# Second message layer's bias: from a small matrix product to ScalarE's copy out of PSUM

### Which function is being tuned?

```python
h = jax.nn.relu(msg_in @ msg_W1 + msg_b1)        # msg_in: x[src], x[dst], edge_attr
messages = h @ msg_W2 + msg_b2
aggregated = jax.ops.segment_sum(messages, dst, num_segments=x.shape[0])
upd_in = jnp.concatenate([x, aggregated], axis=-1)
u = jax.nn.relu(upd_in @ upd_W1 + upd_b1)
updated = u @ upd_W2 + upd_b2
return _layer_norm(x + updated, ln_gamma, ln_beta)
```

### What was edited?

A product in the setup folds msg_b2 into a column, m2_ub. In each block the three-row bias product goes, ScalarE copies the bank to a new tile bgT in SBUF and adds m2_ub on the way, and VectorE's scan reads bgT. TensorE may refill the bank once that copy is done.

```diff
+            more(dY_ps[1][:, 3 * D + 2:3 * D + 3], u1[:, 1, :], m2_b[:, :])
...
-                after(pe, b_agg, k.n)
-                first(bG_ps[:, 0:BL], m2u[:, :], bhT[:, :])
-                more(bG_ps[:, 0:BL], bias[:, 1, 0, :], ones3[:, :]).then_inc(b_g_ps, 1)
+                after(pe, b_gT, k.n)
+                first(bG_ps[:, 0:BL], m2u[:, :], bhT[:, :]).then_inc(b_g_ps, 1)
...
+            def b_copy_g(k):
+                if not k.within(0, NB):
+                    return
+                act.wait_ge(b_g_ps, k.n + 1)
+                after(act, b_agg, k.n)
+                act.activation(bgT[:, :], bG_ps[:, 0:BL], ACT.Identity, bias=m2_ub[:, 0:1]).then_inc(b_gT, 1)
...
             def phase3(k):
                 b_copy(k)
+                b_copy_g(k.back(1))
                 b_norm(k.back(4))
...
+            cp(m2_ub[:, :], dY_ps[1][:, 3 * D + 2:3 * D + 3])
...
-                dve.wait_ge(b_g_ps, k.n + 1)
+                dve.wait_ge(b_gT, k.n + 1)
...
-                scan(baT[k.slot][:, ::-1], next_b[k.slot][:, ::-1], bG_ps[:, BL - 1::-1], carry, ALU.mult, ALU.add).then_inc(b_agg, 1)
+                scan(baT[k.slot][:, ::-1], next_b[k.slot][:, ::-1], bgT[:, ::-1], carry, ALU.mult, ALU.add).then_inc(b_agg, 1)
```

More of the change, by code:

```diff
@@ L134, in build @@
         shift = sb("shift", [P, 1])
+        m2_ub = sb("m2_ub", [P, 1])
         u1_sb = sb("u1_sb", [P, 1])
@@ L269, in build @@
         bhT = sb("bhT", [P, BL])
+        bgT = sb("bgT", [P, BL])
         baT = [sb(f"baT{i}", [P, BL]) for i in range(2)]
@@ L341, in build @@
         b_u = sem("b_u")
+        b_gT = sem("b_gT")
         b_w, b_ss, b_sds, b_rss, b_r, b_stats, b_mvs, b_nm, b_o = (
```

### What did one profiled run look like?

One profiled execution on the slowest core, in us unless ns is written; L12 is line 12 of the kernel. 1 busy time (PEld: TensorE's weight loads), 2 busy tenths in 40 slices (PEclk: granted clock), 3 DMA queues, 4 the chain that ended last, 5 costly groups with the idle time before them and its releaser, 6 DMA issues. The chain is left out here.

```text
span 2699.1 us, 66067 instructions
## 1 busy us (share of the span) xinstructions
PE 2221.3 (82%) x14671; PEld 1694.5 (63%) x14671; DVE 2241.9 (83%) x9639; ACT 1843.5 (68%) x5943; POOL 1647.5 (61%) x1642
## 2 busy tenths in 40 slices
PE   0677767778778888758999999999999699999997
PEld 0555545556565655537777777777777477777775
DVE  7478887988887898967999999899999867778776
ACT  0377765666565777627888888888888755555554
POOL 3777604665555556544666666666666467777775
PEclk9889988999998999979999999999999899999998
DMA  1277765655555565664666666666666555555553
GB/s 29 80 262 271 272 245 172 212 191 199 200 196 190 191 208 193 195 127 138 200 201 211 210 210 206 204 212 210 211 208 206 168 141 148 145 147 146 145 141 80
DMA packets 336730, 493.98 MB, mean 183 GB/s; under 512 B 52893, under 2 KB 248470, under 8 KB 336654
## 3 DMA queue, kind: packets, MB, share of 16 engines
q1 hardware_dynamic: 282062, 391.88, 44.8%
q0 software_dynamic: 54592, 101.31, 14.2%
HBM read 262.65 MB, written 235.32 MB: 184 GB/s over the span
## 5 line engine op out<-in xcount | busy, mean ns | idle before, releaser
L624 POOL DMA_INDIRECT ya<-in_edge_attr,trec x216 | 209.4, 969 | 269.9 <-DMA ya_d<-ya 219.0
L1064 ACT ACTIVATE dx<-ds,zero,d_rs 128x128 f32<-128x128 f32 x784 | 330.9, 483 | 29.0 <-DMA x_nodes<-dx 28.2
L1102 ACT ACTIVATE junk<-bank,neg_off 128x256 bf16<-128x256 f32 (+1 forms) x416 | 217.5, 523 | 156.4 <-PE bank L713 155.6
L710 PE MATMUL bank<-ident,dx 128*128 128x128 f32 x1568 | 246.0, 293 | 93.1 <-DMA dx<-in_x 42.9
L624 POOL DMA_INDIRECT xs<-in_x,trec x216 | 234.8, 1087 | 139.5 <-DMA trec<-trec_d 73.9
L1160 ACT ACTIVATE dx<-ds,nm,rs 128x128 f32<-128x128 f32 x784 | 312.0, 483 | 6.8 <-DVE nm L1636 2.0
L624 POOL DMA_INDIRECT xd<-in_x,x_idx x196 | 186.8, 953 | 194.6 <-DVE as L1702 155.6
L627 POOL DMA_INDIRECT trec_d<-rec,t_i x196 | 213.5, 1089 | 101.2 <-issue 63.1
L627 POOL DMA_INDIRECT x_d<-ax,last_idx x196 | 215.0, 1097 | 95.0 <-issue 78.0
L710 PEld LDWEIGHTS bank<-ident,dx 128*128 128x128 f32 x1568 | 184.0, 148 | 130.9 <-issue 61.6
L624 POOL DMA_INDIRECT ya_s<-ya_d,ya_idx x196 | 193.4, 987 | 89.5 <-issue 59.1
(11 more groups left out here) (342 smaller groups left out, 6660.4 us busy)
## 6 DMA issues: line engine op xcount, KB each, us to landing
dx<-in_x SPq DMA_DIRECT2D x98, 512.0 KB
x_d<-dx SPq DMA_DIRECT2D x98, 512.0 KB
x_nodes<-dx SPq DMA_DIRECT2D x98, 512.0 KB
dx<-x_nodes SPq DMA_DIRECT2D x98, 512.0 KB, 4.4
out<-dx SPq DMA_DIRECT2D x98, 512.0 KB, 3.1
ya_d<-ya SPq DMA_DIRECT2D x54, 520.0 KB, 4.9
wt<-in_L_gnn_W_rel SPq DMA_DIRECT2D x216, 64.0 KB
prev_r<-prev_d SPq DMA_DIRECT2D x98, 128.0 KB
```

What stands on the lines that cost most here:

```text
L624: pool.indirect_dma_start(dst, None, table, bass.IndirectOffsetOnAxis(at, 0)).then_inc(s, 16)
L710: return pe.transpose(ps, rows_, ident[0:n, 0:n])
L1064: ins = act.activation(dx1[u.slot][:, t, :], ds[u.slot][:, t, :], ACT.Identity, bias=zero[:, 0:1], scale=d_rs[:, t:t + 1])
L1102: act.activation(junk[:, t % 2, 0:width], rank_ps[t % 2][:, 0:width], ACT.Relu, bias=neg_off[:, 0:1], accum_out=rank[b.slot][:, t:t + 1]). ...
```

### How long did it take before?

| | |
|---|---|
| median of 3 runs | 2698.03 us |
| profiled execution, its own time | 2700.85 us |
| its span | 2699.1 us |
| busy in the span: TensorE, VectorE, ScalarE, GpSimd | 82%, 83%, 68%, 61% |
| ScalarE's ReLU out of PSUM with a bias, 128x256 (L1201), mean | 475 ns |
| VectorE's scan of the sums out of PSUM, 128x256 (L1794), mean | 741 ns |
| last stage, stretch of 2150 to 2650 us: ReLU L1208 waits for VectorE | 76.8 us in 92 waits |
| same stretch: scan L1784 waits for TensorE | 76.5 us in 90 waits |
| same stretch: weight load of the second layer waits for ReLU L1201 | 24.1 us in 44 waits |

### What was predicted before the run?

The prediction took a two-block loop over VectorE, ScalarE and TensorE as the last stage's bound, with GpSimd near its limit: 0.1 us times 98 blocks is 10 us, from 2698 to 2688 us, 2680 to 2700 in 8 of 10.

### Did it help?

The edit saved 0.56% of the run time.

The changed kernel takes 2686.26 us (median of 14 runs) against 2700.99 us for the kernel before in the same runs: ratio 0.9944, 95% interval 0.9927 to 0.9961, so 15 us less, 10 to 20 us by the interval. The prediction was 2688 us, in a range of 2680 to 2700, from 2698 us before.

A forecast was written before the change was run, and what follows sets the result against it.

The forecast's parts named there:

- TensorE's 97%: Last stage: TensorE is 97% busy, which suggests all it sheds is gained; the prediction said it is not alone on the path.
- a loop over two blocks: Last stage: VectorE, ScalarE and TensorE's queue take 10.67 us per two blocks; one bias product inside, so 10.46 us after.
- GpSimd is near its limit and caps the gain at 16 us: Last stage: GpSimd needs 5.17 us per block against 5.33 now, so at most 0.16 us per block, 16 us in all.
- ScalarE has room for the copy: Last stage: the added copy takes 0.48 us; ScalarE is 59% busy with about 0.8 us free, so it should fit.
- the price of the product on TensorE: Last stage: without the bias product TensorE sheds 0.21 us per block, the spacing from its start to the next product's.
- The forecast of 10 us: Last stage: the loop gains 0.1 us per block, times 98 blocks is 10 us, giving 2688 us.
- The feared other side: Last stage, slower block: ScalarE's copy delays next norm and sums by 0.1 us net, about 2708 us; slower given 0.10.

### Why was the prediction right, and a little short?

The main cause of the gain: the bias product leaves TensorE's queue in the last stage. With the product taken out and nothing put in its place, the kernel took 0.9940 of the time before, the same as the whole change (0.9944, interval 0.9927 to 0.9961); with ScalarE's copy and the scan from SBUF in place but the product kept, it took 1.0004.

What held, point by point:

- That TensorE's 97% did not mean that all it sheds is gained. It sheds 0.32 to 0.40 us per block, by the time from the second layer's start to the centre product two products on, and the kernel gains 0.131 us per block (5.291 to 5.160 us). The rest became waiting, as said: TensorE's weight load waited 21.4 us for the first ReLU between 2200 and 2600 us before, and 37.2 us after.
- That a loop over two blocks (VectorE's chain, ScalarE's squares and ReLU, TensorE's queue, back to VectorE) sets the pace before the change, with one bias product in it. In the traces it fell from 10.67 to 10.25 us in the pair of blocks shown. But the pairs differ: before, the one shown is among the longest, and after, among the shortest. From scan to scan over 82 blocks, two blocks took 10.58 us before and 10.32 us after, when GpSimd set the pace. With half of GpSimd's scatters left out in both kernels, so that GpSimd's own work does not set the pace, a block takes 5.319 us before and 5.119 us after: 0.200 us per block, or 0.40 us per loop. That fits one product at 0.40 us; no run counted the products in the loop by itself.
- That GpSimd is near its limit and caps the gain at 16 us. The gain was 15 us. After the change GpSimd's two gathers and two scatters, with 0.30 us of issue each, take 5.16 us, which is the block time; with half of the scatters left out the changed kernel's block falls to 5.119 us. The cap itself was read too wide: the prediction took 5.33 us for a block, from one long pair, where the mean is 5.291 us, so GpSimd's 5.17 us left 0.12 us per block, 12 us over 98 blocks, and not 16. The steady blocks gained 0.131 us each, 13 us; the rest of the 15 lies in the first and last blocks and outside the stage, and the interval is 10 to 20 us.
- That ScalarE has room for the copy. It takes 0.47 us; the scan of the sums waits 0.18 us for it in about every other block, and the kernel with neither product nor copy is not faster (5.158 against 5.160 us per block). Both run at GpSimd's 5.16 us, so a small price of the copy could hide there.

What was off is one term of the sum: the price of the product on TensorE. The prediction took 0.21 us, from the product's start to the next one's start. Measured across its neighbours, from the second layer's start to the centre product, it is 1.37 - 0.97 = 0.40 us in the block of the loop and 0.32 us in the other: before, the weights of the three-row product were loaded only when the product ahead was nearly through, and the load behind it started only with its own product. The rows show this order; why the loads wait was not tried. With 0.40 us in place of 0.21 us the loop gives 0.2 us per block, 20 us over 98 blocks; GpSimd's limit then leaves 0.13 us, 13 us, with 14 us measured in the stage (514.1 to 500.3 us). The forecast of 10 us was short because the product was priced too low, and near because GpSimd cut off most of what that missed. That 2688 us came so close to 2686.26 us is in part luck: the forecast started from 2698 us, and the kernel before measured 2700.99 us beside the changed one.

The feared other side, a copy that lengthens the loop, did not come: with the copy in place and the product kept the block took 5.297 us against 5.291 us before the change.

### What carries over to other kernels?

Price a small product by what its neighbours gain without it, from the start of the product ahead to the start of the second one behind, and not by the spacing to the next start: here that is 0.40 against 0.21 us, and with the product in place the weight loads around it did not run ahead. Before summing the savings of a busy engine, find the loop that closes over several blocks and the engine with the least slack beside it: here GpSimd had 0.12 to 0.13 us per block left, and that is what the change could bring. When two different kernels come out at the same block time to 0.002 us, look for the engine without gaps, and then check that its operations have their usual length: with the copy added and the product kept GpSimd had hardly a gap either, at 5.297 us, because some of its gathers were stretched. Relieving the engine decides; here it gave 0.04 us.

### What did the runs show of the hardware?

- GpSimd's indirect transfers took 0.94 to 1.02 us of work and at least 0.30 us of issue each in most blocks, so that four take about 5.16 us. They can be stretched: with the copy added and the product kept, 37 of 151 gathers took 1.20 to 1.41 us, and the four about 5.30 us.
- VectorE's operations can be held by GpSimd's until these end: a pair of products took 0.67 in place of 0.48 us and ended 0.05 us behind GpSimd's scatter. In the changed kernel its mean is 346 ns against 297 ns before, in the same stretch. With half of the scatters left out the hold does not go: the mean is 315 ns in the changed kernel and 316 ns in the kernel before. That this hold is how GpSimd sets VectorE's pace fits the rows (scatters a constant 1.59 or 1.86 us behind ScalarE, no waits on GpSimd's transfers), but it is not shown; no run isolates it.
- The scan of the sums gains nothing from reading SBUF in place of PSUM: 748 to 755 ns in the three kernels with the copy, 741 to 742 ns in the three without.
